# First block of layer one in two half-key runs, weighing on VectorE alone, value weights folded first, the turn to layer two one slot later

## The edit

Block 0 gets two runs of half the keys, as blocks 4 to 6 have; its second run uses the maximum over all keys, and its first run is scaled by the exponential of the difference. In layer two the second run now subtracts its own maximum clipped at the first run's, so that only the first run needs a factor; the scaling moves from GpSimd into VectorE's weighing. The fold of the value weights and the first half of the values move ahead in the opening, and in the step list the turns, convolutions, keys and queries of blocks 0 to 2 stand one slot later, and several `values` stand behind the natural scores of their slot.

```diff
@@ -26,12 +26,12 @@
 WARM_UP = 10
 
 
+HALVED = (0, 4, 5, 6)
+RUNS_0 = [(0, 0), (0, 1), (1, 0), (2, 0), (3, 0)]
 RUNS_1 = [(4, 0), (5, 0), (6, 0), (4, 1), (5, 1), (6, 1), (7, 0)]
-RUNS = [(t, 0) for t in range(QUARTERS)] + RUNS_1
+RUNS = RUNS_0 + RUNS_1
 RUN = {run: n for n, run in enumerate(RUNS)}
 WHOLE = 2 * QUARTERS - 1
-WEIGHED = [run for run in RUNS_1 if run[1] == 1]
-COPIED = [(t, 0) for t, h in WEIGHED]
 
 
 NAT = [(0, c, h) for q in range(0, CHUNKS, 2) for h in range(2) for c in (q, q + 1)]
@@ -40,29 +40,29 @@
 
 
 STEPS = [
-    ("st", 0, 0), "nat", "nat",
-    ("st", 0, 1), "g1", ("values", 0, 0), "nat", "nat", ("combine", 1, 0),
-    ("st", 0, 2), ("values", 0, 1), "nat", ("negmax", 1, 0),
-    ("st", 0, 3), ("values", 0, 2), "nat",
+    ("st", 0, 0), "nat",
+    ("st", 0, 1), ("negmax", 0, 1), "nat", ("values", 0, 0), "g1", "nat",
+    ("st", 0, 2), "nat", ("combine", 1, 0), ("values", 0, 1),
+    ("st", 0, 3), ("negmax", 1, 0), ("values", 0, 2), "nat",
     ("st", 1, 0), ("values", 0, 3), "nat",
-    ("st", 1, 1), ("values", 1, 0), ("turn", 0), "nat", ("combine", 2, 0),
-    ("st", 1, 2), ("values", 1, 1), ("conv", 0), "nat", ("negmax", 2, 0),
-    ("st", 1, 3), ("values", 1, 2), ("k", 0), ("q", 0), "nat",
-    ("st", 2, 0), ("values", 1, 3), "nat",
-    ("st", 2, 1), ("values", 2, 0), ("turn", 1), "nat", ("combine", 3, 0),
-    ("st", 2, 2), ("values", 2, 1), ("conv", 1),
-    ("st", 2, 3), ("negmax", 3, 0), ("values", 2, 2), ("k", 1), ("q", 1),
-    ("st", 3, 0), ("values", 2, 3), "nat",
-    ("st", 3, 1), ("values", 3, 0), "nat", ("combine", 4, 0), ("turn", 2),
-    ("st", 3, 2), ("values", 3, 1), ("conv", 2), "nat", ("negmax", 4, 0),
-    ("st", 3, 3), ("values", 3, 2), ("k", 2), ("q", 2), "nat", ("combine", 5, 0),
-    ("st", 4, 0), ("values", 3, 3), "nat",
-    ("st", 4, 1), "nat", ("combine", 6, 0), ("negmax", 5, 0), ("values", 4, 0), ("turn", 3),
-    ("st", 5, 0), ("values", 4, 1), ("conv", 3), ("negmax", 6, 0),
-    ("st", 5, 1), ("values", 5, 0), ("k", 3), ("q", 3),
-    ("st", 6, 0), ("values", 5, 1), "nat", "nat", ("combine", 4, 1),
-    ("st", 6, 1), ("values", 6, 0), "nat", ("negmax", 4, 1), "nat", ("combine", 5, 1),
-    ("st", 4, 2), ("values", 6, 1), "nat", "nat", ("combine", 6, 1),
+    ("st", 1, 1), ("values", 1, 0), "nat",
+    ("st", 1, 2), ("turn", 0), "nat", ("combine", 2, 0), ("values", 1, 1),
+    ("st", 1, 3), ("negmax", 2, 0), ("conv", 0), ("values", 1, 2), "nat",
+    ("st", 2, 0), ("values", 1, 3), ("k", 0), ("q", 0), "nat",
+    ("st", 2, 1), ("values", 2, 0), "nat",
+    ("st", 2, 2), ("turn", 1), "nat", ("combine", 3, 0), ("values", 2, 1),
+    ("st", 2, 3), ("negmax", 3, 0), ("conv", 1), ("values", 2, 2),
+    ("st", 3, 0), ("values", 2, 3), ("k", 1), ("q", 1),
+    ("st", 3, 1), ("values", 3, 0), "nat", ("turn", 2), "nat", ("combine", 4, 0),
+    ("st", 3, 2), "nat", ("conv", 2), ("values", 3, 1), ("negmax", 4, 0),
+    ("st", 3, 3), "nat", ("combine", 5, 0), ("values", 3, 2), ("k", 2), ("q", 2),
+    ("st", 4, 0), ("negmax", 5, 0), ("values", 3, 3),
+    ("st", 4, 1), "nat", "nat", ("combine", 6, 0), ("turn", 3), ("values", 4, 0),
+    ("st", 5, 0), ("conv", 3), ("values", 4, 1), ("negmax", 6, 0),
+    ("st", 5, 1), ("k", 3), ("q", 3), ("values", 5, 0),
+    ("st", 6, 0), "nat", "nat", ("combine", 4, 1), ("values", 5, 1),
+    ("st", 6, 1), "nat", ("values", 6, 0), ("negmax", 4, 1), "nat", ("combine", 5, 1), ("values", 6, 1),
+    ("st", 4, 2), "nat", "nat", ("combine", 6, 1),
     ("st", 4, 3), ("negmax", 5, 1), ("values", 4, 2), "nat",
     ("st", 5, 2), ("values", 4, 3), "nat", ("negmax", 6, 1),
...
@@ -90,7 +90,7 @@
 
 
 ST = order("st")
-NEGMAX = {(0, 0): 0, **{run: n + 1 for run, n in order("combine").items()}}
+NEGMAX = {(0, 0): 0, (0, 1): 1, **{run: n + 2 for run, n in order("combine").items()}}
 SPREAD = [(0, 0), *order("negmax")]
 
 def banks(*uses):
@@ -99,21 +99,20 @@
 
 
 def in_nat(step):
-    return step[0] == "nat" or step[0] == "negmax" and step[1] < QUARTERS
+    return step[0] == "nat" or step[0] == "negmax" and step[1:] in RUNS[2:RUN[6, 0]]
 
 
 def in_post(step):
-    return step[0] in ("turn", "conv", "k", "q") or step[0] == "negmax" and step[1] >= QUARTERS
-
-
-FIRST_NATS = [("nat", n) for n in range(4)]
-NAT_RING = banks(*FIRST_NATS, ("negmax", 0, 0), *filter(in_nat, STEPS))
-POST_RING = banks("fold", "g0", "g1", *filter(in_post, STEPS))
+    return step[0] in ("g1", "turn", "conv", "k", "q") or step[0] == "negmax" and not in_nat(step)
+
+
+NAT_RING = banks(*(("nat", n) for n in range(4)), *filter(in_nat, STEPS))
+POST_RING = banks(("fold",), ("g0",), ("negmax", 0, 0), *filter(in_post, STEPS))
 
 
 def run_of(t, u):
 
-    if t < QUARTERS or t == WHOLE:
+    if t not in HALVED:
         return (t, 0), range(UNITS)
     h = u // (UNITS // 2)
...
@@ -250,19 +247,19 @@
             return (theta_max, MAX_ROW_0) if t < QUARTERS else (q, MAX_ROWS_1[h])
 
         def spread_ring(t, h):
-            return (NAT_RING if t < QUARTERS else POST_RING)["negmax", t, h]
+            return (NAT_RING if in_nat(("negmax", t, h)) else POST_RING)["negmax", t, h]
 
         def spread_bank(t, h):
-            return (nat if t < QUARTERS else post)[spread_ring(t, h)]
+            return (nat if in_nat(("negmax", t, h)) else post)[spread_ring(t, h)]
 
         def acc_left(n):
 
             t, h = RUNS[n]
-            if t < QUARTERS:
...
+            if t not in HALVED:
                 return x1t_ready, 2 * t + 2
-            if (t, h) in COPIED:
-                return acc_copied, COPIED.index((t, h)) + 1
-            return both_ready, 2 * WEIGHED.index((t, h)) + 2
+            if h == 0:
+                return acc_copied, HALVED.index(t) + 1
+            return both_ready, 2 * HALVED.index(t) + 2
 
         def sums_of(n, c):
 
...
@@ -359,7 +355,7 @@
                 n = ST[t, u]
                 pe.wait_ge(*placed(t, run_of(t, u)[0][1]))
                 if t < QUARTERS:
-                    pe.wait_ge(theta_hi_ready, theta_piece(t))
+                    pe.wait_ge(theta_hi_ready, min(t, 2) + 1)
                     pe.wait_ge(theta_lo_ready, theta_piece(t))
                     if t == 0 and u % 2 == 0:
                         pe.wait_ge(phi_lo_ready, u // 2 + 1)
...
@@ -445,11 +441,12 @@
             for h in range(2):
                 projection(h)
             pe.wait_ge(rows_ready, 2)
-            for n in range(3):
-                nat_scores(n)
             fold()
+            nat_scores(0)
+            nat_scores(1)
+            g_values(0)
+            nat_scores(2)
             nat_scores(3)
-            g_values(0)
             pe.wait_ge(ident_ready, 1)
             spread_negmax(0, 0)
...
@@ -501,18 +498,25 @@
             def close(t, u):
 
                 (t, h), units = run_of(t, u)
-                if (t, h) in COPIED and u == units[-1]:
+                if t in HALVED and h == 0 and u == units[-1]:
                     n = RUN[t, h]
                     act.wait_ge(acc_ready, 2 * n + 2)
-                    copy(acc_q[t - QUARTERS][:, :, :], acc[n % 2][:, :, :P + 1]).then_inc(acc_copied, 1)
+                    copy(first[HALVED.index(t)][:, :, :], acc[n % 2][:, :, :P + 1]).then_inc(acc_copied, 1)
 
             def place_negmax(t, h):
                 act.wait_ge(negmax_spread, SPREAD.index((t, h)) + 1)
                 operand, r = max_row(t, h)
+                if (t, h) == (0, 1):
+
+                    act.wait_ge(st_ready, ST[0, UNITS // 2 - 1] + 1)
                 copy(operand[r:r + 1, quart(t)], spread_bank(t, h)[r:r + 1, :QUART]).then_inc(negmax_placed[t, h], 1)
                 if h == 1:
-                    act.wait_ge(shift_ready, 2 * WEIGHED.index((t, h)) + 2)
-                    run(factor[:, t - QUARTERS, :, :], shift[:, t - QUARTERS, :, :], ACT.Exp).then_inc(factor_ready, 1)
+
+                    of = HALVED.index(t)
+                    if t == 0:
+                        act.wait_ge(own_ready, 1)
+                    less = own[:, of, :] if t == 0 else negmax[:, t, 1, :].bitcast(f32)
+                    run(factor[:, of, :], less, ACT.Exp).then_inc(factor_ready, 1)
 
             def copy_x1(t):
                 act.wait_ge(made["turn"], t + 1)
@@ -543,17 +547,17 @@
             act.wait_ge(first_loaded, 16)
             theta_high(0)
             phi_with_one(1)
+            folded()
             phi_high(0)
-            folded()
             phi_high(1)
+            g_copied(0)
             place_negmax(0, 0)
-            g_copied(0)
             for name, *of in STEPS:
                 if name in part:
                     part[name](*of)
                 if (name, *of) == ("exp", 0, 0):
                     theta_high(1)
-                if (name, *of) == ("exp", 0, 3):
+                if (name, *of) == ("exp", 0, 2):
                     act.wait_ge(late_loaded, 16)
                     copy(w_qk[:, :], w_late[:, W_Q:W_Q + 2 * P]).then_inc(wqk_rounded, 1)
 
...
@@ -590,21 +594,41 @@
             def combine(t, h):
```

(126 more changed lines are left out.)

## What the kernel has to compute

```python
# layer 0 (CI = 64)
phi, theta, g = w_phi @ x + b_phi, w_theta @ x + b_theta, w_g @ x + b_g
attn = softmax(theta.T @ phi, axis=-1)              # 1024 x 1024
x1 = w_mask @ (attn @ g.T).T + b_mask + x
# layer 1 (Ck = 16)
q = w1b @ relu(w1a @ x1 + b1a) + b1b
k = w2b @ relu(w2a @ x1 + b2a) + b2b
S = softmax(q.T @ k, axis=-1)                        # 1024 x 1024
out = x1 + x1 @ S.T
```

## Baseline

| | |
|---|---|
| measured time, median of 3 | 73.62 us (73.48 to 73.65) |
| the profiled execution's own time | 73.54 us |
| its span on the slowest core | 71.8 us (all cores 70.4 to 71.8) |
| TensorE matmul busy | 65.8 us, 92% of the span |
| VectorE busy | 41.5 us, 58% |
| ScalarE busy | 39.5 us, 55% |
| GpSimd busy | 10.2 us, 14% |
| granted TensorE clock, slowest core | 0.999 |

### One profiled run, no edit

One profiled execution on the slowest core, in us unless ns is written; L12 is line 12 of the kernel. 1 busy time (PEld: TensorE's weight loads), 2 busy tenths in 40 slices (PEclk: granted clock), 3 DMA queues, 4 the chain that ended last, 5 costly groups with the idle time before them and its releaser, 6 DMA issues.

```text
span 71.8 us, 1369 instructions; the slowest of 8 cores (70.4 to 71.8 us)
## 1 busy us (share of the span) xinstructions
PE 65.8 (92%) x478; PEld 60.9 (85%) x478; DVE 41.5 (58%) x101; ACT 39.5 (55%) x81; POOL 10.2 (14%) x21
## 2 busy tenths in 40 slices
PE   4999867999999999999999998999998999999940
PEld 4998346999999997999799997997887999999930
DVE  0000899978349638960387068922697769967050
ACT  0800846873633487455945596479936746555400
POOL 7700410079000000000000000000005165100000
PEclk9999999999999999999999999999999999999999
DMA  0772730000000000000000000000000000022202
GB/s 1 133 146 89 283 119 0 0 0 0 0 9 0 0 0 0 0 0 9 0 5 0 0 5 0 0 9 0 0 0 0 0 0 0 0 82 73 73 0 73
DMA packets 1812, 1.99 MB, mean 28 GB/s; under 512 B 205, under 2 KB 1678, under 8 KB 1806
## 3 DMA queue, kind: packets, MB, share of 16 engines
q1 hardware_dynamic: 1584, 1.77, 8.5%
q10 hardware_dynamic: 222, 0.14, 0.8%
HBM read 1.38 MB, written 0.52 MB: 27 GB/s over the span
## 4 chain that ended last, share of the span: by engine, by line
PE 79%; ACT 7%; DVE 7%; issue 2%; DVEq 0%
PE acc L403 33%; PE nat L347 11%; PE st L443 6%; PE st L373 5%; PE st L376 5%; PE st L374 5%; PE post L329 3%; PE post L422 2%; PE acc L311 2%; PE post L355 2%; ACT hid_f L465 2%; ACT hid L465 2%; DVE part_max L587 2%; PE post L403 2%; PE post L414 1%
## 5 line engine op out<-in xcount | busy, mean ns | idle before, releaser
L499 ACT ACTIVATE probs<-st 128x512 f32<-128x512 f32 x32 | 19.1, 596 | 12.4 <-PE st L374 6.3
L587 DVE TENSOR_REDUCE part_max<-nat 128x1 f32<-128x512 f32 x32 | 21.3, 687 | 4.6 <-PE nat L347 4.1
L403 PE MATMUL acc<-g_val,probs 128*128 128x129 f32 x128 | 16.9, 274 | 0.0
L403 PEld LDWEIGHTS acc<-g_val,probs 128*128 128x128 f32 x128 | 15.7, 191 | 0.0
L403 PE MATMUL acc<-v_val,probs 128*128 128x129 f32 x112 | 15.2, 275 | 0.0
L403 PEld LDWEIGHTS acc<-v_val,probs 128*128 128x128 f32 x112 | 13.9, 191 | 0.1
L373 PE MATMUL st<-theta,phi 128*128 128x256 f32 x32 | 9.1, 305 | 0.5 <-ACT theta_max L512 0.5
L734 POOL TENSOR_SCALAR first<-acc_q,factor 128x129 f32<-128x129 f32 x6 | 3.6, 616 | 39.7 <-ACT factor L515 39.7
L374 PE MATMUL st<-theta_max,phi_one 65*128 65x256 f32 x32 | 8.4, 283 | 0.0
L347 PE MATMUL nat<-phi_one,theta_max 65*128 65x512 f32 x16 | 7.0, 465 | 0.9 <-DVE part_max L587 0.7
L376 PE MATMUL st<-q,k 128*128 128x256 f32 x32 | 7.2, 305 | 0.2 <-ACT q L512 0.2
(11 more groups left out here) (69 smaller groups left out, 79.7 us busy)
## 6 DMA issues: line engine op xcount, KB each, us to landing
x_sb<-x_dram SPq DMA_DIRECT2D x4, 128.0 KB, 4.3
xt<-x_turned_dram SPq DMA_DIRECT2D x1, 512.0 KB, 3.2
out_dram<-res SPq DMA_DIRECT2D x3, 128.0 KB, 2.0
w_late<-late_dram SPq DMA_DIRECT2D x1, 192.0 KB, 3.4
out_dram<-res SPq DMA_DIRECT2D x2, 64.0 KB, 1.7
w_first<-w_dram ACTq DMA_DIRECT2D x1, 68.0 KB, 3.0
w_value<-value_dram ACTq DMA_DIRECT2D x1, 65.0 KB
```

What stands on the lines that cost most here:

```text
L403: last = mm(sums_of(n, c), probs[t, u][:, i, chunk(c)], value[:, 2 * u + i, :], start=clears, stop=u == units[-1] and i == 1, skip_group_c ...
L499: run(probs[t, u][:, :, :], st[n % 2][:, :].rearrange("p (m n) -> p m n", m=2), ACT.Exp).then_inc(probs_ready, 1)
L587: vec.reduce_max(part_max[:, layer, c, h:h + 1], nat[NAT_RING["nat", n]][:, :], AX.X, negate=False).then_inc(part_max_ready, 1)
```

## Forecast, written ahead of the run

The prediction took TensorE to bound the kernel nearly everywhere. From 73.6 us it took 0.4 for the opening and 0.45 for the middle, with the tail untouched, giving 72.75 us, range 72.1 to 73.4 us.

## Timing with the edit

The kernel with the change takes 71.94 us (median of 4 runs, 71.84 to 72.03) against 73.64 us before (73.48 to 73.71). The direction was right, the size was not. In one of 14 later executions of the kernel before, and in three of ten of it with the new weighing alone, one core's granted clock was 0.954 and the time 76.1 to 76.2 us; the ratios leave them out.

A forecast was written before the change was run, and what follows sets the result against it.

The forecast's parts named there:

- The direction: Whole kernel: faster by over 0.3% at chance 0.83, within 0.3% at 0.08, slower at 0.09.
- The middle: TensorE's waits outside opening and tail, 0.82 us in all: about 0.45 us of them saved.
- the halving: Middle: only half of the waits that are there taken as gain, about 0.45 us.
- that mechanism: Middle: a slot later gives hidden layers, maxima and placed rows about 1 us more before TensorE meets them.
- The opening's net: Opening: first scores 0.6 to 0.7 us earlier, less one more spread of 0.23 us; net gain 0.4 us.
- two maxima fewer: Opening, VectorE: with half the keys two row maxima are enough, which takes 1.3 us off.
- the early fold: Opening, TensorE: folding ahead of the first natural scores costs about 0.45 us, some 0.15 hidden; 0.3 given back.
- ScalarE's early copy: Opening: copying the first value half, 0.59 us, ahead of placing the maximum costs another 0.35 us or so.
- the spread: Block 0: its second run costs TensorE one more spread of 0.23 us.
- The weighing: VectorE's weighing and GpSimd's lost work: off TensorE's queue, no term in the sum.
- The way to the other side: Block 0: value weights land after the projections, or VectorE falls behind TensorE's queue; 74.0 us, slower at chance 0.09.

## Review

### Why the gain was twice the forecast

**Main cause.** The change makes TensorE, which bounds the kernel, wait less, in two places of unequal worth. Most comes from the order behind the opening: with the new order, banks and weighing but the old opening the kernel took 72.42 us against 73.60, so 1.18 us of the 1.7. The rest, 0.48 us, is the new opening on top of that (72.42 to 71.94). The forecast gave them 0.45 and 0.4 us. The time also depends on when the input arrives. Counted in the traces from the end of the projections to the last group of value products, which leaves that out, the two parts are 1.10 and 0.57 us.

**The middle was undersized: this is the step that failed.** The forecast added up TensorE's time without work, 0.82 us outside opening and tail, and took half of what it had. But a product counts as busy until its modelled end, past the point where the next one could start. At 53.64 us of the kernel before a natural tile started, and the next scores at 54.32, 0.68 us later, where the chain of waits gives such a tile 0.23; the profile counts 0.20 us of idle time there, and the queue lost 0.45:

```profile
53.64 0.47 PE L347 MATMUL nat<-k,q 128*128 128x512 f32 x1
54.32 0.50 PE L376 MATMUL st<-q,k 128*128 128x256 f32 x2 [0.20 <-ACT q L512]
```

Counted by starts, the stretch from the first scores to the last group of value products fell from 55.80 to 54.70 us with order, banks and weighing alone: 1.10 us, more than all the idle time that the busy rows showed. So two things made the term small: the halving, for which no row spoke, and the reading of busy time, by which even the whole of it would have been 0.82.

**Where in the middle.** With only the turns, convolutions, keys and queries of blocks 0 and 1 put back a slot earlier, the changed kernel took 72.58 us, so their later slot is worth 0.64 us by the medians and 0.84 by the traces. The forecast had that mechanism right: about one slot more for the hidden layer and the placed row. It is worth about as much as the new order, banks and weighing with the old opening save up to the first scores of block 4, the first block of layer two: 0.73 us. The other 0.37 us come behind them, where values stand behind the natural scores and two spreads have other banks; which of these brings it isn't shown.

**The opening's net was near, its account was wrong.** Forecast: two maxima fewer take off 1.3 us, the early fold gives 0.3 back, ScalarE's early copy 0.35, the spread 0.23; net 0.4. Measured: 0.48 net, 0.57 by the traces. Counted from the end of the projections, the first scores come 1.03 us sooner (4.59 to 3.56). Of two maxima's 2.65 - 1.29 = 1.36 us the fold took 0.15 (the maxima start 0.82 us after the projections, 0.67 before) and ScalarE's copy about 0.15 (the row is placed 0.56 us after the spread starts, 0.41 before): both prices were set too high. Against that, TensorE takes 0.45 us longer from the first scores to the last group of value products than with the old opening, and the forecast had only the second spread there, 0.23. With fold and first values put back late this stretch is 0.30 us shorter than in the changed kernel, so 0.15 us of the 0.45 come with the second run and 0.30 with the early fold and values. All of the 0.30 is lost in block 0: from its first scores to those of block 1 the changed kernel takes 19.21 - 11.74 = 7.47 us, the one with the late fold 19.77 - 12.60 = 7.17, and from there on they keep pace. In part it is VectorE, still at its maxima:

```profile
15.30 1.97 DVE L591 TENSOR_REDUCE part_max<-nat 128x1 f32<-128x512 f32 x3
...
15.85 0.28 PE L370 MATMUL st<-theta_max,phi_one 65*128 65x256 f32 x1
16.04 0.49 PE L343 MATMUL nat<-phi_one,theta_max 65*128 65x512 f32 x1
```

This natural tile of the changed kernel starts 0.19 us after the product ahead of it, with the late fold 0.12. Its bank comes free with the first of the three maxima, 0.69 us after 15.30. What makes the rest of the 0.30 isn't shown. So the net came near in part by luck: the first scores came 0.4 us earlier than forecast, and the stretch behind them lost 0.2 us more.

**The early fold and values aren't only a cost but the condition.** The forecast booked the early fold as 0.3 us given back. With fold and first values put back late and block 0 still in two runs, the kernel took 72.66 us: 0.72 us lost, and the half run worth nothing, since the spread of its maximum stood behind the value products in TensorE's queue. The kernel before shows the same queue:

```profile
10.74 1.16 PE L329 MATMUL post<-w_gm,x_sb 128*128 128x128 f32 x8
...
11.38 0.16 DVE L595 TENSOR_REDUCE negmax<-part_max 128x2 fp32r<-128x4 f32 x1
...
11.74 0.38 PE L355 MATMUL nat<-ident,negmax 128*128 128x128 f32 x2
12.15 0.36 ACT L512 CAST theta_max<-nat 1x256 fp32r<-1x256 f32 x1 [0.59 <-PE nat L355]
```

The spread starts 1.00 us after the first of eight value products. With the late fold it starts 0.99 us after the first of them, though its maximum had been ready for 1.56 us. So in the kernel before the products held the spread as much as the four maxima did, and taking two maxima away alone brought nothing: from the end of the projections to the first scores it was 4.73 us with the late fold, 4.59 before. The other way round, with the early fold and block 0 whole, it took 75.31 us, as TensorE ran dry for 1.4 us and then, on the slowest core, ran at half clock for some 6.8 us. Neither paid alone; together they bring 0.48 us. The forecast saw neither, as it followed VectorE's chain and not what stood in TensorE's queue ahead of the spread.

**The weighing was called neutral.** By itself it isn't: put into the kernel before, it cost 0.42%, some 0.2 to 0.3 us (73.83 us against 73.57), as the clipping now stands between the maximum and its spread and adds 0.21 us to that path for block 4. In the changed kernel the values stand there, and no such wait is seen.

**The way to the other side** (value weights late, VectorE behind in block 0, for 74.0 us) didn't come about at that size. The fold started at 8.02 us, right behind the projections; the second maximum of block 0 was there at 12.78 us and its spread started at 13.01, with no wait. A small part of it did: VectorE has a share in the 0.30 us of block 0 above. And with the old order and the new opening TensorE waited 1.7 us for VectorE ahead of two spreads and 1.1 us ahead of a third, and the kernel took 79.3 us: the risk is real, and the order decides whether it comes.

### What to carry to other kernels

Where an engine is nearly always busy (92% here) and its ends are modelled, measure its lost time from start to start against the back-to-back pace; the idle column shows a part only. When a result is made sooner, look at what stands in the consumer's queue ahead of its use: here a shorter chain on one engine paid only where the work in between was moved too, and what was moved had to leave the consumer enough to do. The parts of this change weren't additive: test the whole less one part as well as one part alone.

### What the runs showed of the hardware

TensorE's clock can fall for a short wait in the middle of a busy kernel. With block 0 whole and an early fold, 1.4 us without work were followed by a granted clock of 0.50 (1.2 GHz) from about 12.4 to 19.3 us. With the new opening under the old order a wait of 1.7 us was followed by 0.50 from about 28 to 31 us; a like wait at 36.3 to 38.3 us in the same run was followed by 1.00. Of that run's cores, three show the difference: core 2 took 74.6 us at a granted clock of 1.000, core 3 took 76.3 and core 4 77.6, both at 0.978. Core 4 lost the clock behind the first of these waits; core 3 kept it there and had 0.61 from 36 to 40 us, behind the second; core 2 had 1.00 throughout. So the same gap in the same program cost one core the clock and not another, and the time is that of the slowest. In the traces of the kernels before and after, the slowest core ran at 1.00 in all stretches but the last one of the kernel before (0.99), with at most 0.64 us idle at a time between the projections and the tail. The Trainium skill, in "TensorE: Matmul & The Clock Gate", section "What's actually happening", says that a gate lowers the engine's clock from 2.4 to 1.2 GHz when it has been idle and raises it again when it is busy; the granted clocks of 1.00, 0.50 and 1.00 in these stretches agree with that.
